# Transposing a scaled fp16 split of x with DMAs instead of TensorE, in a fused two-block residual kernel

**Profile.** One profiled execution on the slowest core, in us unless ns is written; L12 is line 12 of the kernel. 1 busy time (PEld: TensorE's weight loads), 2 busy tenths in 40 slices (PEclk: granted clock), 3 DMA queues, 4 the chain that ended last, 5 costly groups with the idle time before them and its releaser, 6 DMA issues.

```text
span 1021.0 us, 21831 instructions
## 1 busy us (share of the span) xinstructions
PE 974.4 (95%) x8536; PEld 734.8 (72%) x8536; DVE 568.7 (56%) x1264; ACT 311.8 (31%) x559; POOL 302.7 (30%) x540
## 2 busy tenths in 40 slices
PE   2679889999999999999999999999999999999998
PEld 2457757868686777868687786868687786868694
DVE  5869774736465564636465563636465464636443
ACT  3846542312232322313232232312232232312211
POOL 1321216150513315150513315150523316150020
PEclk9999999999999999999999999999999999999999
DMA  9840403030300203030300203030200303030000
GB/s 208 308 152 5 169 30 109 4 109 2 110 3 28 85 4 110 4 109 1 97 16 11 103 4 109 4 109 2 91 22 4 109 4 109 3 110 1 12 22 21
DMA packets 28192, 64.18 MB, mean 63 GB/s; under 512 B 5937, under 2 KB 9210, under 8 KB 28090
## 3 DMA queue, kind: packets, MB, share of 16 engines
q1 hardware_dynamic: 20394, 34.47, 10.6%
q0 software_dynamic: 7168, 28.32, 8.4%
q10 hardware_dynamic: 528, 0.00, 0.0%
HBM read 50.98 MB, written 11.80 MB: 61 GB/s over the span
## 4 chain that ended last, share of the span: by engine, by line
PE 90%; DVE 5%; issue 3%; ACT 1%; DMA 1%; POOL 0%; POOLq 0%; DVEq 0%; ACTq 0%
PE gu_ps L1364 44%; PE d_ps L1386 22%; PE gu_ps L1376 7%; PE o_ps L1306 3%; PE h_ps L1293 3%; PE o_ps L1420 2%; PE d_ps L1391 1%; PE h_ps L1335 1%; PE o_ps L1421 1%; PE h_ps L1345 1%; DMA w_sess_g<-in_L_cond_W_sess,idx 1%; DVE w_gu L982 1%; PE d_ps L1276 1%; DVE sq_own L931 1%; PE h_ps L1336 1%
## 5 line engine op out<-in xcount | busy, mean ns | idle before, releaser
L1364 PE MATMUL gu_ps<-xT,w_gu 128*128 128x256 f16 x4224 | 490.3, 273 | 1.6 <-DVE w_gu L982 1.6
L1364 PEld LDWEIGHTS gu_ps<-xT,w_gu 128*128 128x128 f16 x4224 | 406.5, 98 | 72.1 <-issue 16.5
L1386 PE MATMUL d_ps<-dn,act_t 128*128 128x512 f16 x1056 | 238.4, 379 | 2.0 <-DVE dn L982 2.0
L757 ACT ACTIVATE th<-gu_ps,u_gu 128x256 f32<-128x256 f32 x176 | 81.3, 470 | 340.7 <-PE gu_ps L1376 339.6
L1386 PEld LDWEIGHTS d_ps<-dn,act_t 128*128 128x128 f16 x1056 | 101.5, 98 | 116.3 <-ACT dn L670 2.2
L1081 DVE SCALAR_TENSOR_TENSOR silu<-th,gu_ps 128x256 f32<-128x256 f32 x176 | 73.7, 419 | 185.5 <-ACT th L757 185.5
L1376 PE MATMUL gu_ps<-tT,b_gu 128*128 128x128 f16 x1408 | 107.3, 219 | 2.3 <-DVE tT L1067 1.5
L1376 PEld LDWEIGHTS gu_ps<-tT,b_gu 128*128 128x128 f16 x1408 | 93.2, 98 | 6.8 <-ACT tT L747 1.7
L1084 DVE SCALAR_TENSOR_TENSOR act<-gu_ps,u_gu,silu 128x256 f32<-128x256 f32 x176 | 85.2, 484 | 6.2
L1122 DVE SCALAR_TENSOR_TENSOR o_tile<-d_ps,a_exp,x 128x512 f32<-128x512 f32 x32 | 24.0, 751 | 102.3 <-PE d_ps L1391 102.3
L1071 DVE TENSOR_REDUCE a_max<-act 128x1 f32<-128x256 f32 x176 | 72.6, 413 | 1.8
(11 more groups left out here) (197 smaller groups left out, 994.7 us busy)
## 6 DMA issues: line engine op xcount, KB each, us to landing
x<-in_x SPq DMA_DIRECT2D x32, 256.0 KB, 5.1
out<-o_tile SPq DMA_DIRECT2D x32, 256.0 KB, 4.8
b_up_tab<-bg_out SPq DMA_DIRECT2D x8, 352.0 KB, 3.9
wgu_st<-in_L_cond_W_down SPq DMA_DIRECT2D x2, 1376.0 KB, 8.6
wgu_st<-in_L_cond_W_gate SPq DMA_DIRECT2D x1, 2560.0 KB, 12.6
wgu_st<-in_L_cond_W_up SPq DMA_DIRECT2D x1, 2560.0 KB, 12.6
dn<-in_L_cond_A_down SPq DMA_DIRECT2D x1, 1376.0 KB, 6.6
w_gu<-in_L_cond_B_gate SPq DMA_DIRECT2D x2, 640.0 KB
```

The costliest lines, as they stand in the source:

```text
L757: nc.scalar.activation(th[:, (t.par + c) % 2, :], gu_ps[(t.par + c) % 2][:, 0, :], ACT.Tanh, scale=u_gu[t.par][:, 0:1].bitcast(F32)).then_ ...
L1364: nc.tensor.matmul(bank[:, g, :], w_gu[:, h, i, columns(g)], xT[t.par][:, j, h, :], start=g + h + k == 0, stop=False)
L1386: nc.tensor.matmul(d_ps[s][:, :], act_t[:, i, c, s * P:(s + 1) * P], w_dn[:, c, j, :], start=first and k == 0, stop=False)
```

**Timings so far.**

| what | value |
|---|---|
| time, median of 3 runs | 1024.24 us (1023.95 to 1024.38) |
| the profiled execution's own time | 1023.03 us |
| span of the profile | 1021.0 us |
| TensorE (PE) busy | 974.4 us, 95% |
| VectorE (DVE) busy | 568.7 us, 56% |
| ScalarE (ACT) busy | 311.8 us, 31% |
| GpSimd (POOL) busy | 302.7 us, 30% |
| chain that ended last | PE 90%, DVE 5%, issue 3% |
| mean granted TensorE clock | 0.998 |

**Task.**

```python
def first(x, session_ids, channel_counts, seq_lens, W_sess, b_sess, W2, b2):
    xm = x * cmask[:, :, None]
    h = jnp.einsum('bct,bch->bht', xm, W_sess[session_ids]) + b_sess[session_ids][:, :, None]
    out = jnp.einsum('bht,hs->bst', jax.nn.gelu(h, approximate=False), W2) + b2[None, :, None]
    return out * tmask[:, None, :]

def second(x, ...):
    def lora_add(base, inp, A, B):
        t = jnp.einsum('bri,bni->bnr', A[layer_idx][lora_indices], inp)
        return base + jnp.einsum('bor,bnr->bno', B[layer_idx][lora_indices], t) * 0.5
    gate = lora_add(jnp.einsum('bnh,fh->bnf', x, W_gate), x, A_gate, B_gate)
    up = lora_add(jnp.einsum('bnh,fh->bnf', x, W_up), x, A_up, B_up)
    act = jax.nn.silu(gate) * up
    return lora_add(jnp.einsum('bnf,hf->bnh', act, W_down), act, A_down, B_down)

x = x + first(x, ...)      # x: (128, 32, 512) f32
x = x + second(x, ...)
```

**Patch.** The scaled hi and lo halves are now made from `x1` in SBUF, in its own layout, into a new fp16 buffer `x_split` (it shares its place with `x_in`, in the first two tiles with `ad_g`). SyncE then issues one transposing DMA for each half tile from it into `xT`; the TensorE transposes and their two PSUM banks' waits are gone. The LoRA chain of the next tile stays behind chunk 9 on TensorE and waits for the DMAs; the first block moves ahead by one chunk and `x_hi`, `x_lo` by two. The set-up's warm-up matmuls are 6 and 4 instead of 4 and 5, and the weight scale is computed in another order. Left out below: declarations, bank bookkeeping.

```diff
@@ -211,6 +211,9 @@
         tdT = sb("tdT", [P, 2, TOK], F16)
+        under = ExitStack()
+        x_split_s = [sb(f"x_split_{s}", [P, 4 * H], F16, under) for s in range(SPT)]
+        under.close()
         x_in = [sb(f"x_in_{s}", [P, 2, H], F32R) for s in range(SPT)]
...
@@ -226,6 +229,9 @@
         x_in_early = sb("x_in_early", [P, 2, H], F32R, early)
+        early.close()
+        early = ExitStack()
+        x_split_early = sb("x_split_early", [P, SPT, 2 * H], F16, early)
         early.close()
...
@@ -374,6 +378,10 @@
+        def x_split(t, s):
+            return x_split_early[:, s, :] if isinstance(t.n, int) and t.n < 2 else x_split_s[s][:, :]
         def is_first(t):
...
@@ -399,6 +407,12 @@
                              ).then_inc(x_loaded[t.par][s], 16)
+            def transpose_x(t, s):
+                sp.wait_ge(xhi_ready, SPT * t.n + s + 1)
+                sp.wait_ge(xlo_ready, SPT * t.n + s + 1)
+                sp.dma_start_transpose(xT[t.par][:, :, :, s * P:(s + 1) * P].rearrange("p t c n -> p (t c) n"),
+                                       x_split(t, s)[:, 0:2 * H]).then_inc(xT_loaded, 16)
...
@@ -444,6 +458,8 @@
+            for s in range(SPT):
+                transpose_x(Tile(0, 0), s)
             sp.wait_ge(s_pps, G_AB)
...
@@ -454,6 +470,8 @@
+            for s in range(SPT):
+                transpose_x(Tile(0, 1), s)
             sp.wait_ge(s_phi, G_DAB)
...
@@ -461,6 +479,9 @@
             def step(t, has_next, load_more):
+                if has_next and not is_first(t):
+                    for s in range(SPT):
+                        transpose_x(t.next(), s)
                 for s in range(SPT):
...
@@ -616,6 +637,7 @@
                 pool.wait_ge(s_plo, G_AD)
+                pool.wait_ge(xT_loaded, 16 * SPT * 2)
                 gather_ad(t, [0])
...
@@ -714,6 +736,7 @@
                 wait(sc, h_ready, 2 * q)
+                wait(sc, xT_loaded, 16 * SPT * t.n)
                 nc.scalar.activation(first_block_parts(t, s)[0][:, 0, :], x1[t.par][:, s, :], ACT.Copy).then_inc(xin_hi_ready, 1)
...
@@ -736,10 +759,9 @@
-                sc.wait_ge(xT_psum, SPT * t.n + s + 1)
+                sc.wait_ge(x1_ready, SPT * t.n + s + 1)
                 sc.wait_ge(xs_ready, 3 * t.n + 1)
-                nc.scalar.activation(xT[t.par][:, 0, :, s * P:(s + 1) * P],
-                                     xT_ps[s][:, :].rearrange("p (c n) -> p c n", c=HC), ACT.Copy,
+                nc.scalar.activation(x_split(t, s)[:, 0:H], x1[t.par][:, s, :], ACT.Copy,
                                      scale=x_exp[:, 2:3].bitcast(F32)).then_inc(xhi_ready, 1)
...
@@ -827,10 +849,10 @@
                     split_x(n, 0)
-                    extra = {3: [lambda: hidden(n, 0), lambda: split_x(n, 1)],
-                             4: [lambda: first_out(n, 0), lambda: hidden(n, 1)],
-                             6: [lambda: first_out(n, 1)],
-                             8: [lambda: x_hi(n, 0), lambda: x_hi(n, 1)],
+                    extra = {2: [lambda: hidden(n, 0), lambda: split_x(n, 1)],
+                             3: [lambda: first_out(n, 0), lambda: hidden(n, 1)],
+                             5: [lambda: first_out(n, 1)],
+                             6: [lambda: x_hi(n, 0), lambda: x_hi(n, 1)],
                              10: [lambda: t_hi(n)]}
...
@@ -954,22 +975,24 @@
                 f = k_f[which]
-                exponents(at, 2, m, f[:, K_A:K_B + 1], TOP)
+                negated_exponents(at, 2, m, f[:, K_A:K_B + 1])
+                chained(nc.vector.tensor_scalar(f[:, K_A:K_B + 1], f[:, K_A:K_B + 1], float(TOP), None, ALU.add))
                 powers(scale[:, which, K_A:K_B + 1], k_i[which][:, K_A:K_B + 1], f[:, K_A:K_B + 1]).then_inc(ready, 1)
-            def scales_w(which, at, m, ready):
+            def scales_w(which, at, m, sums, ready):
                 f = k_f[which]
-                exponents(at, 1, m, f[:, 4:5], TOP)
                 chained(nc.vector.tensor_tensor(f[:, 5:6], f[:, K_A:K_A + 1], f[:, K_B:K_B + 1], ALU.add))
                 chained(nc.vector.tensor_scalar(f[:, 3:4], f[:, 5:6], float(-LORA_BITS[which]), None, ALU.add))
-                chained(nc.vector.tensor_tensor(f[:, K_W:K_W + 1], f[:, 3:4], f[:, 4:5], ALU.min))
+                dve.wait_ge(s_sq_all, sums)
+                negated_exponents(at, 1, m, f[:, 4:5])
+                chained(nc.vector.scalar_tensor_tensor(f[:, K_W:K_W + 1], f[:, 4:5], float(TOP), f[:, 3:4], ALU.add, ALU.min))
+                powers(scale[:, which, K_W:K_W + 1], k_i[which][:, K_W:K_W + 1], f[:, K_W:K_W + 1]).then_inc(ready, 1)
                 const(nc.vector.tensor_scalar(ku[:, which:which + 1], f[:, K_W:K_W + 1], float(-EXP1),
                                               float(-(TOP - 1 + which) * EXP1), ALU.mult, ALU.add))
                 chained(nc.vector.tensor_scalar(f[:, K_T:K_T + 1], f[:, K_W:K_W + 1], f[:, 5:6], -1.0, ALU.subtract, ALU.add))
-                powers(scale[:, which, K_W:K_T + 1], k_i[which][:, K_W:K_T + 1], f[:, K_W:K_T + 1]).then_inc(ready, 1)
-                dve.wait_ge(ready, 1)
+                chained(powers(scale[:, which, K_T:K_T + 1], k_i[which][:, K_T:K_T + 1], f[:, K_T:K_T + 1]))
                 mask = lora_mask[which][:, :]
...
@@ -1043,10 +1066,9 @@
                 dve.wait_ge(xs_ready, 3 * t.n + 1)
-                at = xT[t.par]
-                nc.vector.scalar_tensor_tensor(at[:, 1, :, s * P:(s + 1) * P], xT_ps[s][:, :].rearrange("p (c n) -> p c n", c=HC),
-                                               x_exp[:, 2:3].bitcast(F32), at[:, 0, :, s * P:(s + 1) * P],
-                                               ALU.mult, ALU.subtract).then_inc(xlo_ready, 1)
+                both = x_split(t, s)
+                nc.vector.scalar_tensor_tensor(both[:, H:2 * H], x1[t.par][:, s, :], x_exp[:, 2:3].bitcast(F32),
+                                               both[:, 0:H], ALU.mult, ALU.subtract).then_inc(xlo_ready, 1)
...
@@ -1151,17 +1173,16 @@
             lo_parts(G_A + 8, G_AB)
+            x_scale(first)
             dve.wait_ge(s_ld["wg"], 32)
             dve.wait_ge(s_zero["w"], 2)
             largest(SQ_W + 2, in_wgu[:, 8 * H:FC * H])
+            for s in range(SPT):
+                x_lo(first, s)
             dve.wait_ge(s_ld["wu"], 32)
             largest(SQ_W + 3, in_wgu[:, FC * H:FC * H + FC * H // 2])
             squared(SQ_W + 2, SQ_W + 4)
-            x_scale(first)
-            for s in range(SPT):
-                x_lo(first, s)
-            dve.wait_ge(s_sq_all, 2)
-            scales_w(GU_SET, SQ_W, 6, s_scale["gu_w"])
+            scales_w(GU_SET, SQ_W, 6, 2, s_scale["gu_w"])
             x_unscale(first)
...
@@ -1180,12 +1201,11 @@
                 if has_next:
-                    extra = {2: [lambda: x_in_lo(n, 0)],
-                             3: [lambda: x_in_lo(n, 1)],
-                             4: [lambda: first_out(n, 0)],
-                             6: [lambda: first_out(n, 1), lambda: x_max_own(n)],
-                             7: [lambda: x_scale(n), lambda: x_unscale(n)],
-                             8: [lambda: x_lo(n, 0), lambda: x_lo(n, 1)],
+                    x_in_lo(n, 0)
+                    extra = {2: [lambda: x_in_lo(n, 1)],
+                             3: [lambda: first_out(n, 0)],
+                             5: [lambda: first_out(n, 1), lambda: x_max_own(n)],
+                             6: [lambda: x_scale(n), lambda: x_lo(n, 0), lambda: x_lo(n, 1), lambda: x_unscale(n)],
                              9: [lambda: lora_t(n)]}
...
@@ -1306,23 +1320,9 @@
-            def transposes(t, s):
-                pe.wait_ge(x1_ready, SPT * t.n + s + 1)
-                if s == 0:
-                    wait(pe, xlo_ready, SPT * t.n)
-                    if isinstance(t.n, int) and t.n == 1:
-                        pe.wait_ge(s_plo, G_X + 1)
-                else:
-                    wait(pe, gelu_ready, 2 * SPT * (t.n + 1))
-                for c in range(HC):
-                    mm = nc.tensor.transpose(xT_ps[s][:, c * P:(c + 1) * P], x1[t.par][:, s, c * P:(c + 1) * P], ident[:, :])
-                mm.then_inc(xT_psum, 1)
             def lora_t(t):
-                pe.wait_ge(xhi_ready, SPT * (t.n + 1))
-                pe.wait_ge(xlo_ready, SPT * (t.n + 1))
+                pe.wait_ge(xT_loaded, 16 * SPT * (t.n + 1))
                 pe.wait_ge(ag_ready, SPT * BPS * (t.n + 1))
...
@@ -1449,13 +1449,11 @@
             prep_transposes(G_A + 8, G_AB)
-            for s in range(SPT):
-                transposes(first, s)
             prep_transposes(G_AB, G_AHEAD)
-            keep_warm(4, h_ps[0])
+            keep_warm(6, h_ps[0])
             lora_t(first)
             pe.wait_ge(ob_ready, SPT)
-            keep_warm(5, o_ps)
+            keep_warm(4, o_ps)
             for c in range(EARLY):
...
@@ -1464,10 +1462,9 @@
                 if has_next:
-                    extra = {3: [lambda: hidden(n, 0)],
```

(24 more changed lines are left out.)

**Outcome.** The kernel now needs 1.3% less time.

In its own runs the changed kernel took 1011.51 us (median of 4, 1006.86 to 1015.07 us), the kernel before 1024.31 us (1023.95 to 1025.06 us). The ratio is 0.9871 with a 95% interval of 0.9823 to 0.992. The profiled execution took 1008.72 us; its span is 1006.8 us.

The account below looks back on a forecast made before the run. The prediction took TensorE, busy for 95% of the span, to bound the tiles. Savings of 13.3 us in tiles and perhaps 1 us in the set-up gave 1024.2 less 14, about 1010 us; it predicted 1011 us, range 1005 to 1042 us.

Parts of the forecast that it names:

- eight f32 transposes a tile: In TensorE's stream: without them the next chunk follows in 0.44 us, not 1.33; 0.89 us a tile, 13.3 us over 15 tiles.
- the second issue: Second transposing DMA of a tile: issued about 4.5 us after chunk 6, wanted behind chunk 9, leaving 4.7 us.
- a landing near that of a plain load: Transposing DMAs in each tile: a plain 256 KB load lands in 5.1 us, so the transposes land about in time.
- a stall of a few tenths: TensorE waiting for the transposing DMAs in the tiles: a few tenths of a us at most.
- The strongest rival that the prediction named: Second DMA lands 8 us after issue; TensorE stands 3.3 us a tile, 1060 us; slower by over 0.2% given 0.29.
- The set-up: Before the tile loop: earlier power of the weight scale and missing transposes give perhaps 1 us.
- the prediction's sum: Whole kernel: 13.3 us from the tiles and perhaps 1 us from the set-up, taken as 14 us saved.

**Why the prediction was right in size, and which step it lacked.**

- Main cause. The prediction said that TensorE bounds the tiles and that eight f32 transposes a tile cost 0.89 us in its stream. Shown: the interval between tiles fell from 57.71 to 56.83 us on average, 12.3 us over 14 intervals; with the eight transposes put back into the stream of the changed kernel, with nobody reading what they write, the ordinary interval was 57.71 us again and the kernel took 1023.8 us, 15.2 us more than the changed kernel beside it (1008.6 us). 12.5 us of that are 14 times 0.89 us; 2.7 us were waits for late loads of x in its profile. The transposing DMAs, the fp16 split in SBUF and the absence of any eviction of the transposes from PSUM were all still in that kernel, so none of them is what pays in the tiles.
- The DMAs land in time, by two errors that went opposite ways. The prediction put the second issue 4.5 us after chunk 6, with 4.7 us left, and took a landing near that of a plain load (5.1 us), with a stall of a few tenths. Measured: the first issue comes 4.2 us after the start of that chunk's LoRA product, each issue takes 1.3 us on SyncE, which the prediction left out, so the second starts at 5.5 us with 4.1 us left. At 5.1 us of landing it would have been 1.0 us late in every tile, by an estimate from these numbers 14 us over 14 tiles, all that the transposes gave. Landing took 3.2 us, so 0.9 us are left, with no stall in the tiles of its two profiles. That is not much: in the kernel with the transposes put back, three tiles in a row had landings of up to 4.9, 5.0 and 4.2 us. That the margin is real was shown by taking it away: with the split one chunk (3.07 us) later TensorE waited 2.0 us in each of 14 tiles. The Trainium skill, page "Advanced Engine Details and Errata", section "X-Bar Transpose (TRN2)", says that transposing DMAs on this chip are as fast as regular ones. The trace agrees as far as it goes, with 3.2 us against 4.9 us for the load and 4.7 us for the store of the same 256 KB; both have HBM at one end, and no plain copy within SBUF was timed. The Trainium skill, page "VectorE: DVE Perf Modes", section "The three transpose paths", gives 1309 ns for one 128x128 bf16 block by DMA. An estimate from that page for the eight blocks here, one after another, would be 10.5 us; the measurement decides, and it is 3.2 us for all eight.
- The strongest rival that the prediction named was two DMAs that hold TensorE up by 3.3 us a tile, 1060 us in all. It did not come. The price that it put on such a wait was too low: the kernel with the later split waited less, 2.0 us a tile, and took 1061.1 us in its one run, as the granted clock fell to the lower level after about every second wait, 13.7 us in sum.
- The step that was missing. The prediction had nothing for the move of the next tile's first block to one chunk earlier. The move puts the first products of that block behind chunks 2 and 3, where their x, whose load is issued at the end of the tile before, has just landed as a rule and sometimes has not. The new places alone, with the transposes still on TensorE, made the kernel before 3.0 us slower (ratio 1.0038, 1.0027 to 1.005); in its profile TensorE waited for x in two tiles, 1.50 and 1.02 us. One tile of the kernel with the transposes put back was 1.6 us longer, 1.50 us of which was such a wait. In a second profile of the changed kernel itself TensorE waited so three times, 1.0 us in all. With the first block started one chunk later again and the split left where it is, no interval of its profile was longer than 56.83 us, and there was no wait for the transposing DMAs: they need the earlier split, not the earlier start of the first block. The median then was 1008.0 us, against 1008.6 us when the changed kernel was run again, too close to call a gain.
- The set-up was priced too low. The prediction gave it perhaps 1 us, beside 0.89 us for the transposes in the first tile. In the first pair of profiles the first tile's store came 1.85 us sooner (153.90 against 155.75 us), but between 100 and 160 us the changed kernel had a granted clock of 0.94 and the kernel before 1.00. In two profiles with the changed set-up and a clock of 1.00 there, the store came at 152.31 and 151.96 us, 3.4 and 3.8 us sooner. Less 0.89 us for the first tile, that leaves an estimate of 2.6 to 2.9 us for the set-up. Its order and warm-up counts alone gave 1022.9 against 1024.4 us, with an interval that just includes no change, and started the first gate and up product 0.6 us sooner where the whole change started it 2.8 us sooner; the parts of the rest were not told apart.
- The number itself. 12.3 us of the tiles and 3.4 to 3.8 us ahead of them make 15.7 to 16.1 us, and the changed kernel run again was 15.9 us faster than the kernel before beside it (1008.6 against 1024.5 us); the prediction's sum was 14 us. That the first four times have their median, 1011.5 us, within 0.5 us of the 1011 us predicted is luck: two of them are 1006.9 and 1008.7 us and two are 1014.3 and 1015.1 us.
- Open: what made those two times of 1014.3 and 1015.1 us; in five later ones none was above 1010.9 us. The clock alone does not: the execution of 1014.3 us had a higher mean granted clock (0.992) than that of 1008.7 us (0.985). Late loads of x cost up to 3.4 us in the profiles seen; transposing DMAs that land at 5.0 us instead of 3.2 us, as in one profile, would cost up to 0.9 us a tile (an estimate). That either or both make the 6 us was not shown, as no profile of such a run exists.

**What to carry to other kernels.**

When one engine's stream sets the period, an operation moved off it pays its slot in the stream: here 0.44 against 1.33 us between two products, 0.89 us, where the eight transposes had rows of 0.27 us each, 2.2 us if added up. The price of a DMA in its place is room in the schedule: count from the last input to the first reader, with the issue time of each DMA on its queue, and move no more of the schedule than that room needs, as a piece that is moved earlier can run into its own load. A short wait of TensorE in each tile can cost more than its length: 2.0 us of waiting made the tiles 3.5 us longer on average, with the lower clock that followed and some late loads.

**What was not expected of the hardware.**

- A transposing DMA of 128x1024 fp16 within SBUF took 1.3 us of issue on SyncE and 3.2 us to land, 3.1 us at least and 3.4 us at most in the first profile of the changed kernel; with the transposes put back, three tiles in a row had landings of up to 4.9, 5.0 and 4.2 us, with no load, store or gather beside them. The plain load of x, 4.9 us as median, took 7.5 us in a middle tile of the kernel with the transposes put back, beside gathers.
- Each of them added about 1,056 packets (33,792 over 32), all under 512 B by the page's counts (39,729 against 5,937), and the queue's share of the engines' time rose from 10.6% to 14.9%.
- A wait of 1.5 us left the granted clock at 1.00; waits of 2.0 to 2.3 us, once a tile, were followed in about every second tile by 3.4 us at half the clock.
- The set-up's clock differed between profiles of the same kernel: 0.70 and 0.91 between 20 and 60 us, with the first gate and up product at 61.68 and 61.45 us, and 0.94 and 1.00 between 100 and 160 us, with the first store at 153.90 and 152.31 us.
